# Four buffers in place of two for the split g and the gated y of a mixture of experts, and four semaphores for its scatter-adds

### What is the reference?

```python
# x: 2 x 1024 x 256; c = conditioning network of x, rows of x unchanged in number
scores = softmax(c @ Wg.T)                      # 8 experts
expert_weights, expert_indices = top_k(scores, 2)
gates = one_hot(expert_indices) * normalised expert_weights
h1 = c @ W1.T + low rank(A1, B1) + b1           # 256 -> 512, per expert
h3 = c @ W3.T + low rank(A3, B3) + b3
g = silu(h1) * h3
y_e = g @ W2.T + low rank(A2, B2) + b2          # 512 -> 256, per expert
out = x + sum over the two chosen experts of gate * y_e
```

### What does the change do?

`g_split` becomes four half-precision tiles, laid over `col_hot`, and `y_gated` gets two more tiles, laid over `iota_sn`; both are tables that only the routing uses. So ScalarE's `g_high(i)` waits for the turning of g of tile i - 4 instead of i - 2, and `gated(i)` for the scatter-add of tile i - 4 instead of i - 2. One wait for the matmuls that read `col_hot` (`gates_ps`) is put ahead of ScalarE's tile loop. The scatter-adds signal one of four semaphores instead of one of two, so GpSimd reads four counts into registers and waits for four semaphores where it read and waited for two; the counts are made by VectorE once. The first four scatter-adds wait for all before them.

```diff
--- before.py
+++ after.py
@@ -202,8 +202,11 @@
         pos_col = part(NC_, I32).rearrange("p (k j) -> p k j", k=K)
         pos_tile_f = part(NC_)
         pos_col_f = part(NC_)
-        col_hot = part(NC_ * P // 2, F16).rearrange("p (n c) -> p n c", n=NC_)
-        iota_sn = part(SLOT_TILES * NC_ // 2, F16).rearrange("p (s n) -> p s n", s=SLOT_TILES)
+        col_words = part(NC_ * P // 2)
+        col_hot = col_words.bitcast(F16).rearrange("p (n c) -> p n c", n=NC_)
+        g_split = [col_words[:, n * H:(n + 1) * H].bitcast(F16) for n in range(RB)]
+        iota_words = part(SLOT_TILES * NC_ // 2)
+        iota_sn = iota_words.bitcast(F16).rearrange("p (s n) -> p s n", s=SLOT_TILES)
         assert at[0] <= TILES * D
 
         early_biases = (xT_at + (NB - 1) * DC * BT - at[0]) // BE * BE
@@ -216,9 +219,8 @@
         h3_sb = [part(H) for _ in range(2)]
         silu_sb = [part(H) for _ in range(2)]
         g_sb = [part(H) for _ in range(2)]
-        g_split = [part(H, F16) for _ in range(2)]
         y_sb = [part(D) for _ in range(2)]
-        y_gated = [part(D) for _ in range(2)]
+        y_gated = [part(D) for _ in range(2)] + [iota_words[:, n * D:(n + 1) * D] for n in range(2)]
         slot_rows = part(2 * SLOT_TILES, I32).rearrange("p (n i) -> p n i", n=2)
         slot_gate = part(SLOT_TILES)
         tile_expert = part(SLOT_TILES, I32)
@@ -234,8 +236,8 @@
         started_n = part(SLOT_TILES)
         tile_start = part(SLOT_TILES * E).rearrange("p (i e) -> p i e", e=E)
         first_of = part(SLOT_TILES)
-        add_after_i = part(SLOT_TILES * 2, I32).rearrange("p (i n) -> p i n", n=2)
-        add_after = part(SLOT_TILES * 2, I32).rearrange("p (i n) -> p i n", n=2)
+        add_after_i = part(SLOT_TILES * RB, I32).rearrange("p (i n) -> p i n", n=RB)
+        add_after = part(SLOT_TILES * RB, I32).rearrange("p (i n) -> p i n", n=RB)
         gap = part(TILES)
         e2 = part(TILES)
         den = part(TILES)
@@ -381,7 +383,7 @@
             def turn_g(i):
                 sp.wait_ge(S.g_lo, i + 1)
                 after(sp, S.y_ps, i + 1 - RB)
-                sp.dma_start_transpose(g_turned[i % RB].rearrange("p (c t) -> p c t", t=P), g_split[i % 2]
+                sp.dma_start_transpose(g_turned[i % RB].rearrange("p (c t) -> p c t", t=P), g_split[i % RB]
                                        ).then_inc(g_turned_in[i % RB], 16)
 
             for i in range(RB):
@@ -391,8 +393,8 @@
                     turn_rows(i + RB)
                 turn_g(i)
 
-            sp.wait_ge(S.added0, 16 * ((SLOT_TILES + 1) // 2))
-            sp.wait_ge(S.added1, 16 * (SLOT_TILES // 2))
+            for v, added in enumerate((S.added0, S.added1, S.added2, S.added3)):
+                sp.wait_ge(added, 16 * ((SLOT_TILES + RB - 1 - v) // RB))
 
 
         @block.gpsimd
@@ -533,22 +535,23 @@
 
             def after_experts_before(i):
 
-                even, odd = (pool.value_load(add_after[0:1, i, v:v + 1], min_val=16, max_val=16 * SLOT_TILES)
-                             for v in range(2))
-                pool.wait_ge(S.added0, even)
-                pool.wait_ge(S.added1, odd)
+                added = (S.added0, S.added1, S.added2, S.added3)
+                counts = [pool.value_load(add_after[0:1, i, v:v + 1], min_val=16, max_val=16 * SLOT_TILES) for v in range(RB)]
+                for v in range(RB):
+                    pool.wait_ge(added[v], counts[v])
                 pool.sem_inc(S.passed, 1)
 
             def add_rows(i):
 
-                if i == 1:
-                    pool.wait_ge(S.added0, 16)
-                elif i > 1:
+                if i >= RB:
                     after_experts_before(i)
+                else:
+                    for added in (S.added0, S.added1, S.added2, S.added3)[0:i]:
+                        pool.wait_ge(added, 16)
                 pool.wait_ge(S.y_gated, i + 1)
                 pool.indirect_dma_start(out, bass.IndirectOffsetOnAxis(ap=slot_rows[:, 1, i:i + 1], axis=0),
-                                        y_gated[i % 2], None, compute_op=ALU.add
-                                        ).then_inc((S.added0, S.added1)[i % 2], 16)
+                                        y_gated[i % RB], None, compute_op=ALU.add
+                                        ).then_inc((S.added0, S.added1, S.added2, S.added3)[i % RB], 16)
 
             pool.wait_ge(S.u_out, 16 * NB)
             pool.wait_ge(S.slot_rows, 1)
@@ -557,7 +560,7 @@
             for i in range(ahead):
                 gather_rows(i)
             pool.wait_ge(S.slot_rows, 2)
-            pool.wait_ge(S.add_after, 5)
+            pool.wait_ge(S.add_after, 3 + RB)
             for i in range(SLOT_TILES):
                 if i + ahead < SLOT_TILES:
                     gather_rows(i + ahead)
@@ -694,18 +697,18 @@
 
             def g_high(i):
                 act.wait_ge(S.g, i + 1)
-                if i >= 2:
-                    act.wait_ge((S.g_turned0, S.g_turned1, S.g_turned2, S.g_turned3)[(i - 2) % RB], 16 * ((i - 2) // RB + 1))
-                act.copy(g_split[i % 2][:, 0:H], g_sb[i % 2]).then_inc(S.g_hi, 1)
+                after(act, (S.g_turned0, S.g_turned1, S.g_turned2, S.g_turned3)[i % RB], 16 * (i // RB))
+                act.copy(g_split[i % RB][:, 0:H], g_sb[i % 2]).then_inc(S.g_hi, 1)
 
             def gated(i):
                 act.wait_ge(S.y, i + 1)
                 if i == 0:
                     act.wait_ge(S.slot_gate, 1)
-                if i >= 2:
-                    act.wait_ge((S.added0, S.added1)[i % 2], 16 * (i // 2))
-                act.activation(y_gated[i % 2], y_sb[i % 2], ACT.Copy, scale=slot_gate[:, i:i + 1]).then_inc(S.y_gated, 1)
-
+                if i >= RB:
+                    act.wait_ge((S.added0, S.added1, S.added2, S.added3)[i % RB], 16 * (i // RB))
+                act.activation(y_gated[i % RB], y_sb[i % 2], ACT.Copy, scale=slot_gate[:, i:i + 1]).then_inc(S.y_gated, 1)
+
+            act.wait_ge(S.gates_ps, 1)
             for i in range(SLOT_TILES + LAG):
                 if i < SLOT_TILES:
                     silu_of(i)
@@ -1145,10 +1148,10 @@
             dve.wait_ge(S.add_after, 1)
             dve.tensor_reduce(first_of[one], tile_start[one], AX_X, ALU.max).then_inc(S.add_after, 1)
             dve.wait_ge(S.add_after, 2)
-            for v in range(2):
-                dve.tensor_scalar(add_after_i[one, :, v], first_of[one], 1.0 + v, 1.0 - v, ALU.max, add).then_inc(S.add_after, 1)
-            dve.wait_ge(S.add_after, 4)
-            dve.tensor_scalar(add_after[one], add_after_i[one], 1, 4, ALU.logical_shift_right,
+            for v in range(RB):
+                dve.tensor_scalar(add_after_i[one, :, v], first_of[one], 1.0 + v, RB - 1.0 - v, ALU.max, add).then_inc(S.add_after, 1)
+            dve.wait_ge(S.add_after, 2 + RB)
+            dve.tensor_scalar(add_after[one], add_after_i[one], 2, 4, ALU.logical_shift_right,
                               ALU.logical_shift_left).then_inc(S.add_after, 1)
 
             inv = 1.0 / WSCALE
@@ -1168,7 +1171,7 @@
 
             def g_low(i, v):
                 dve.wait_ge(S.g_hi, i + 1)
-                dve.tensor_tensor(g_split[v][:, H:], g_sb[v], g_split[v][:, 0:H], sub).then_inc(S.g_lo, 1)
+                dve.tensor_tensor(g_split[i % RB][:, H:], g_sb[v], g_split[i % RB][:, 0:H], sub).then_inc(S.g_lo, 1)
 
             def y_of(i, v, at):
                 dve.wait_ge(S.y_ps, i + 1)
@@ -1464,7 +1467,7 @@
 
 SEMAPHORES = """
 ids_in x_first aw_in onehot_ids_in w1_in w1x_in x_rest net_in net_rows_in xT_first xT_rest int_w2_in norm_in out_in lora_scaled w1s_in w3s_in w2s_in x_third lora_k0_in lora_k13_in lora_k2_in
-u_out biases_in added0 added1 const0 const path_now path_in x_ve h_ve c_ve v_ve x_rstd h_rstd c_rstd v_rstd
+u_out biases_in added0 added1 added2 added3 const0 const path_now path_in x_ve h_ve c_ve v_ve x_rstd h_rstd c_rstd v_rstd
 w_sum w_hi w_lo u rows0 rows1 rows2 rows3 y_gated slot_rows slot_gate
 aw_max aw_exp shift_in gain_in lora_in lora_hi lora_lo lora_d_out mlp_h_ps mlp_h xT_ps hT_ps
 prod_t prod_s prod_h xhT hhT l1_ps l2_ps zT u_hi u_lo uT_ps uT lg_ps lg bias_blk gap e2 turned0 turned1 turned2 turned3
```

### What did one profiled run look like?

One profiled execution on the slowest core, in us unless ns is written; L12 is line 12 of the kernel. 1 busy time (PEld: TensorE's weight loads), 2 busy tenths in 40 slices (PEclk: granted clock), 3 DMA queues, 4 the chain that ended last, 5 costly groups with the idle time before them and its releaser, 6 DMA issues.

```text
span 392.3 us, 6898 instructions
## 1 busy us (share of the span) xinstructions
PE 329.1 (84%) x1774; PEld 206.8 (53%) x1775; DVE 274.6 (70%) x636; ACT 144.9 (37%) x267; POOL 222.7 (57%) x232
## 2 busy tenths in 40 slices
PE   0279868999989898997698989989999997999950
PEld 0146345766656675765354455546555564565630
DVE  2587284988788888688973577766677786777730
ACT  1351133545444544532310234343344443443420
POOL 6057335787878676574506224586657467656351
PEclk9988695999999999999577999999999999999995
DMA  7990787972736344199004478999999999989672
GB/s 193 374 350 12 244 290 290 363 242 97 210 76 223 110 170 142 71 324 387 33 2 118 112 112 145 140 154 194 176 158 144 161 141 158 174 137 166 110 95 27
DMA packets 84723, 66.93 MB, mean 171 GB/s; under 512 B 65402, under 2 KB 77450, under 8 KB 83914
## 3 DMA queue, kind: packets, MB, share of 16 engines
q1 hardware_dynamic: 75260, 50.39, 50.6%
q0 software_dynamic: 8768, 14.42, 19.7%
q10 hardware_dynamic: 672, 1.87, 1.5%
HBM read 42.13 MB, written 12.12 MB: 138 GB/s over the span
## 4 chain that ended last, share of the span: by engine, by line
issue 21%; DMA 20%; PE 18%; DVE 16%; POOL 12%; POOLq 6%; ACT 5%; DVEq 1%; SPq 0%; ACTq 0%
DMA out_rows<-region 12%; POOLq L536 5%; POOL region L530 4%; PE bank L1256 4%; PE bank L1268 3%; DMA w_lo<-in_lora 3%; POOL w_lo L446 3%; POOL region L432 2%; DVE region L812 2%; DMA region<-region 2%; POOL out_rows L549 2%; PE bank L1426 2%; DVE region L843 2%; DMA region<-u_rows,region 2%; DVE region L746 1%
## 5 line engine op out<-in xcount | busy, mean ns | idle before, releaser
L1426 PE MATMUL bank<-w_hi,region 128*128 x312 | 100.4, 385 | 7.7 <-issue 5.7
L549 POOL DMA_INDIRECT out_rows<-region x39 | 63.6, 1630 | 59.4 <-ACT region L707 31.6
L446 POOL TENSOR_TENSOR w_lo<-region,w_hi 128x512 f16<-128x512 f32 (+1 forms) x48 | 55.6, 1167 | 20.2 <-ACT w_hi L611 20.1
L1436 PE MATMUL bank<-w_hi,region 128*128 x312 | 57.6, 273 | 5.2 <-DMA region<-region 5.2
L1426 PE MATMUL bank<-w_lo,region 128*128 x156 | 60.1, 385 | 0.0
L530 POOL DMA_INDIRECT region<-u_rows,region x39 | 39.3, 1007 | 29.6 <-issue 23.9
L1426 PEld LDWEIGHTS bank<-w_hi,region 128*128 128x128 f16 x312 | 30.9, 99 | 43.7 <-issue 12.7
L611 ACT CAST w_hi<-region 128x512 f16<-128x512 f32 (+1 forms) x48 | 29.7, 619 | 60.6 <-DVE region L843 60.6
L693 ACT ACTIVATE region<-region 128x512 f32<-128x512 f32 x39 | 24.6, 630 | 69.1 <-DVE region L1159 68.1
L1256 PE MATMUL bank<-region 128*128 128x256 f32 x192 | 48.9, 392 | 0.0
L1436 PE MATMUL bank<-w_lo,region 128*128 x156 | 42.6, 273 | 0.0
(11 more groups left out here) (173 smaller groups left out, 493.6 us busy)
## 6 DMA issues: line engine op xcount, KB each, us to landing
region<-in_W1T SPq DMA_DIRECT2D x8, 512.0 KB, 3.6
region<-in_W3T SPq DMA_DIRECT2D x8, 512.0 KB, 4.1
region<-in_W2T SPq DMA_DIRECT2D x8, 512.0 KB, 4.4
region<-in_biases SPq DMA_DIRECT2D x1, 3840.0 KB, 13.3
u_rows<-region SPq DMA_DIRECT2D x8, 256.0 KB
region<-in_xT SPq DMA_DIRECT2D x1, 1536.0 KB, 13.2
region<-in_x SPq DMA_DIRECT2D x1, 1280.0 KB, 11.2
region<-in_biases SPq DMA_DIRECT2D x1, 1280.0 KB, 9.3
```

The costliest lines, as they stand in the source:

```text
L446: pool.tensor_tensor(w_lo[:, ds(e * WE + h * HALF, HALF)], w_full[h % 3], w_hi[:, ds(e * WE + h * HALF, HALF)], ALU.subtract).then_inc(S.w ...
L549: pool.indirect_dma_start(out, bass.IndirectOffsetOnAxis(ap=slot_rows[:, 1, i:i + 1], axis=0), y_gated[i % 2], None, compute_op=ALU.add).t ...
L1426: last = pe.matmul(bank_[:, :], rowsT[q][:, (part_ + c) * P:(part_ + c + 1) * P], w_[:, ds(at + (w + c * H), H)], start=(n == 0), stop=(n ...
L1436: last = pe.matmul(bank_[:, 0:D], g_[:, t * P:(t + 1) * P], w_[:, ds(at + (2 * DC * H + c * D), D)], start=(n == 0), stop=(n == len(passes ...
```

### How fast was the old version?

| what | value |
|---|---|
| median of 3 runs | 394.94 us (393.19 to 396.55) |
| the profiled execution's own time | 394.06 us |
| its span | 392.3 us |
| TensorE matmul busy | 329.1 us, 84% |
| VectorE, GpSimd, ScalarE busy | 274.6, 222.7, 144.9 us |
| expert stage, first matmul of L1426 to the end | 212.9 to 392.3 us |
| DMA kinds by share of 16 engines, over the span | 50.6% hardware queue, 19.7% software queue |

### Faster or slower?

Run time went up by 2.7%.

The changed kernel takes 403.92 us (403.22 to 408.42, 4 runs) against 394.06 us (392.65 to 396.55, 4 runs) of the kernel before beside it: a ratio of 1.0267, 95% interval 1.0173 to 1.0362. Timed again later on one chip it was 404.63 against 394.64 us, ratio 1.0217 (1.0151 to 1.0282).

A forecast was written before the change was run, and what follows sets the result against it. TensorE was taken to set the expert stage's pace at 3.9 us per tile; 394.9 us less 3.5 us for about 60% of 6 us of gaps, with nothing added for GpSimd, gave 391.4 us, range 387.3 to 396.0 us.

The forecast's parts named there:

- Two such pieces make 3.9 us, just TensorE's 3.9 us, and part of them hides: GpSimd's queue: two added pieces of 0.35 us lengthen its 3.20 us cycle to 3.9 us, partly hidden behind the gather.
- The gain of 3.5 us: Middle of the expert stage, 230 to 370 us: about 60% of the 6 us it could give back, 3.5 us.
- ScalarE's waits for buffers: ScalarE's 8.1 us before y_gated and 8.6 us before g_split are removed; PSUM banks and tile lag absorb most.
- missing matmuls: TensorE's stretches at 250 and 310 us fall 9 and 20 matmuls short of the fullest, 4.8 us.
- The strongest way to the other side: GpSimd's cycle becomes 4.2 us, each load and wait costing 0.5 us: 402 us; slower by over 1% had chance 0.14.

### Why was the prediction wrong: the cost of four register loads and of an order among the first scatter-adds, and a gain from the buffers that did not show?

**The main cause.** The change makes GpSimd read four wait counts into registers for every scatter-add where it read two. Taking the loads out of the changed kernel, with every wait for the same count given as a constant, brought it from 404.6 us to 398.5 us. That is 6.1 us; as ratios to the kernel before beside it, 1.0217 against 1.0059, it is 1.6% or 6.2 us. The changed kernel is 10.0 us slower than the kernel before, so the loads are the larger part. (The kernel before took 394.6 us beside the runs of 404.6 and 401.5 us, and 395.8 us beside the others.) Two added loads in the kernel before, with nothing else changed, made it 3.6 us slower (399.4 against 395.8 us).

The smaller part is the order among the first scatter-adds. With the waits among tiles 0 to 4 gone as well, which are of one expert, the kernel took 394.6 us, another 4.0 us less (1.7% by the ratios), and with these waits gone and the loads kept it took 401.5 us, 3.1 us less than the changed kernel beside it. The kernel before has some of these waits too, so what the change adds to the order is less than that.

The start times of the scatter-adds show where the loss falls. In the profiled executions the changed kernel's span is 9.3 us longer. From scatter-add 0 to 5 it took 25.5 us against 22.8, from 5 to 30 108.1 us against 101.9, and from 30 to the last 27.2 us against 26.6. The order is in the first of these and the loads are in the second: without the order the first is 21.5 us, and without the loads the second is 101.3 us.

**"Two such pieces make 3.9 us, just TensorE's 3.9 us, and part of them hides" was the step that failed.** The prediction took one piece of GpSimd's queue, 0.35 us, for one load and its wait, added two to an undisturbed cycle of 3.20 us, and put nothing for them into its sum. A load is not one piece. It takes 0.28 us at the least and up to 0.95 us, a register operation of 0.15 us follows, and from one load to the next there are 0.55 us, or 1.11 us for a slow one. Two more at 0.55 us each make the cycle 4.3 us (an estimate), over TensorE's 3.9 us. Where no gather is in between, a scatter-add of the changed kernel comes 2.9 to 3.7 us after the one ahead, and 1.86 us were enough with two loads or none. The first two loads cost nothing measurable (395.2 us without them, 395.8 with them). The likely reason is that they run beside the gather of 0.99 us and the scatter-add of 1.59 us, where the third and fourth do not fit in full. With gathers, the mean step from scatter-add 5 to 30 was 4.33 us in the changed kernel, 4.07 us in the kernel before, and 4.05 us in the changed kernel without loads: 25 steps of 0.28 us are 7.0 us. GpSimd also falls behind: in tiles 5 to 30 a scatter-add started 1.7 us after its gated y was ready in the kernel before, and 5.3 us after it in the changed one, on the mean (2.0 us in the changed one without loads). The Trainium skill, "DMA: Bandwidth & Descriptors", section "Latency and other measured facts", gives about 600 ns as the floor of a `tensor_load`, the operation by which the trace shows these loads. The operation itself is shorter than that in this trace, 0.282 us at the least; the distance from one load to the next, 0.55 us, is close to it.

**The order of the first scatter-adds was described and not priced.** A count of at least one on each of four semaphores, which keeps the register positive, makes tile 3 wait for tile 2 and tile 4 for tile 3, as tiles 1 and 2 waited for the one ahead already, though all of them share an expert. Each waits for a landing, 4.3 us in the median of the first six, and the five took 20.5 us from first to last where 16.0 us are enough. The sum had no term for it; the fifth scatter-add came 3.1 us later than in the kernel before (252.48 against 249.36 us).

**The gain of 3.5 us did not show.** The prediction took what the other engines do not absorb of ScalarE's waits for buffers, 16.7 us in all, as the cause of the missing matmuls, and counted 60% of those as won. The change did take these waits away, but TensorE's missing matmuls did not come back: with the buffers in place and neither loads nor order against them, the profile has 825 matmuls from 230 to 370 us where the kernel before has 824, and the mean step from scatter-add 5 to 30 is the same 4.07 us. That kernel took 394.6 us against 395.8 of the kernel before, 1.2 us less, while its ratio, 0.9893 (0.9845 to 0.9942), is 4.2 us less. So the buffers and the freed order together are worth 1 to 4 us. Which of the two gives it was not separated: no kernel had four buffers with the order of before and no loads.

**How a late GpSimd reaches TensorE.** GpSimd issues the gather of tile i + 8 and then the scatter-add of tile i, in one queue. The sync queue turns rows and g by turns, also in one queue, so a late gather holds up the turning of a g that is ready. The waits of the sync queue's DMA (us in total, times, longest), first of the kernel before, then of the changed one:

```profile
SPq L379 <- DMA region<-u_rows,region: 37.1, 20, 4.3
```

```profile
SPq L381 <- DMA region<-u_rows,region: 49.5, 23, 4.4
```

That is 12.4 us more, and with neither loads nor order it was 27.9 us. But these waits alone do not give the time: with the order and no loads they were 33.6 us, less than in the kernel before, and that kernel was slower than it (398.5 against 395.8 us). A late g then does more than its own wait. The chain of the changed kernel around 260 us:

```profile
249.33 5.64 DMA region<-u_rows,region
...
254.99 1.19 SPq L381
...
256.27 3.26 DMA region<-region
259.53 0.13 issue
259.66 1.48 PE bank L1439 x12
261.14 2.29 issue
263.43 2.95 PE bank L1429 x9
```

The gather at its head is that of tile 12. It was issued at 249.33 us, right behind scatter-add 3, which started 3.7 us after its gated y was ready, since by the order it had to wait for the landing of the one ahead; and its own landing took 5.64 us, where the median of the kernel before is 3.2. The g of tile 8 was ready at 252.2 us and its turning was issued at 256.27 us, 4.1 us later. Scatter-adds 0 to 3 read no counts into registers, so the late one here is the work of the order, and a slow landing was added to it. It is one gap of several; that the loads reach TensorE by the same way in the later ones is likely and not shown.

In the same stretch TensorE's queue had this register load, at the head of its loop:

```profile
L284 PEldq TENSOR_LOAD <-region x1: 2050/2050/2050, 261.0 to 261.0; - x1
```

TensorE had nothing queued when its g landed, so it ran the 12 matmuls of y in 1.48 us and only then came to its loop's load of expert numbers, 2.05 us long. The kernel before has the same loads, with a median of 2.09 us, but mostly has matmuls queued while they run: its idle time for "issue" there is 5.7 us in all, against 11.3 us in the changed one, 10.2 us in those with the loads alone or the order alone, and 7.7 us in the one with neither. A little over 1 us after this gap of 2.29 us the matmuls fell to half the clock for a while (TensorE's weight loads, one for each matmul):

```profile
264.90 0.15 PEld L1429 LDWEIGHTS bank<-w_lo,region 128*128 128x128 f16 x1 [0.28 <-issue]
265.33 0.15 PEld L1429 LDWEIGHTS bank<-w_hi,region 128*128 128x128 f16 x1 [0.28 <-issue]
265.76 0.15 PEld L1429 LDWEIGHTS bank<-w_hi,region 128*128 128x128 f16 x1 [0.28 <-issue]
```

They are 0.43 us apart, where those of full stretches are 0.22 us apart: 1.2 GHz in place of 2.4. The window of 20 us around this has a granted clock of 0.91 and 95 matmuls, and the kernel before has 1.00 and 114 there. The Trainium skill, "TensorE: Matmul & The Clock Gate", section "What's actually happening", has 1.2 GHz as the clock of an idle or cold array, and the trace agrees.

**What was right, and what was luck.** The strongest way to the other side was named as it came, with GpSimd's loads setting the pace at 402 us, against 403.9 measured, but with a chance of 0.14 for slower. Its 0.5 us for a load is near the 0.55 us of the trace, and its step of 4.2 us near the 4.33 us. That the total came so near is luck in part: it left out the order, kept a gain of 3.5 us that did not show, and counted 10.5 us for the loads (35 tiles at 0.3 us over TensorE's 3.9 us), where they cost 6 to 7 us.

### What carries over to other kernels?

Before another register load or semaphore goes into an engine's loop, count what its sequencer does between two pieces of work, from one load's start to the next in the trace and not by the length of one piece; what fits beside the engine's work was free here, and what was over lengthened the step. More buffers pay only if the wait for a buffer is what the bottleneck engine misses: ask which wait ends its gaps, not which engine waits longest. A least count that is there to keep a register's value valid is a real wait, so look at what it makes the first tiles do.

### What did the runs show that was not expected?

- Two register loads for each scatter-add cost nothing that can be measured (ratio 0.9999, interval 0.9956 to 1.0042, without them), and four cost 3.6 us in the kernel before and 6.1 to 7 us in the changed one. Why they cost more in the changed one was not separated.
- TensorE's own load of expert numbers at the head of its loop takes 2 us every four tiles. It is hidden while matmuls are queued, and shows as a gap "issue" of up to 2.4 us when one late transfer has drained the queue; the half clock after it made the gap at 261 us longer by some 1.3 us (an estimate: six matmuls 0.43 us apart in place of 0.22).
- The releaser in brackets named a scatter-add's landing 21 times in the changed kernel (34.2 us). In 13 of them the program made the tile wait for no recent landing: it was neither the first of an expert nor among the first five tiles. In those at the end, the chain of waits, which has the queue's pieces, shows the register loads in that time.
